# Shared-expert results added to the residual a PSUM bank at a time

### What does this kernel compute?

```python
x = x + xattn(layernorm(x), ctx_1024, ...)        # 8 x 512 x 256
h = layernorm(x)
shared_out = gelu(h @ shared_up) @ shared_down    # every row
gates = top-2 of softmax(h @ router_w)            # per row, 8 experts
routed_out = sum over e of gates[e] * (gelu(h @ routed_up[e]) @ routed_down[e])
x = x + (shared_out + routed_out + h)             # h is the normed row, x the row before it
```

### What does the change do?

The sum of a shared tile is done in two instructions, one for each PSUM bank. The first one raises the semaphore `s_y`, the second one `s_yv`, which until now counted the big routed tiles alone, from 1. In every tile but the first, the first down product waits on `s_y` before its row block 0; in shared and big tiles it waits on `s_yv` before its row block 2. The counts in the store of a shared result and in the return of routed rows are changed to match.

```diff
         def store(b):
             sp.wait_ge(s_y, b + 1)
+            sp.wait_ge(s_yv, b + 1)
             sp.dma_start(out_rows[b], acc[b % ACCS]).then_inc(s_out, 16)
...
         def give_back(t):
             pool.wait_ge(s_y, t.T + 1)
             if not t.half:
-                pool.wait_ge(s_yv, t.r + 2)
+                pool.wait_ge(s_yv, t.T + 1)
...
         def down_product(t, f):
             if f == 0:
                 if not isinstance(t.T, int) or t.T > 0:
                     pe.wait_ge(s_y, t.T)
-                if t.r is not None and (not t.half or isinstance(t.r, int) and t.r == BIG):
-
-                    pe.wait_ge(s_yv, t.r + 1)
...
                 for q in range(QT // 2 if t.half else QT):
+                    if f == 0 and q == QT // 2 and (not isinstance(t.T, int) or t.T > 0):
+
+                        pe.wait_ge(s_yv, t.T)
                     at = U * h + q * P
...
         def shared_sum(t):
             v.wait_ge(s_dn, t.c0 + t.steps)
             v.wait_ge(s_acc[t.batch], 16)
-            v.tensor_tensor(acc[t.batch % ACCS], yp, acc[t.batch % ACCS], ALU.add).then_inc(s_y, 1)
-
-        v.sem_inc(s_yv, 1)
+
+            h = QT // 2
+            to = acc[t.batch % ACCS]
+            v.tensor_tensor(to[:, 0:h], yp[:, 0:h], to[:, 0:h], ALU.add).then_inc(s_y, 1)
+            v.tensor_tensor(to[:, h:], yp[:, h:], to[:, h:], ALU.add).then_inc(s_yv, 1)
+
```

### Where does the old version spend its time?

One profiled execution on the slowest core, in us unless ns is written; L12 is line 12 of the kernel. 1 busy time (PEld: TensorE's weight loads), 2 busy tenths in 40 slices (PEclk: granted clock), 3 DMA queues, 4 the chain that ended last, 5 costly groups with the idle time before them and its releaser, 6 DMA issues. The chain is left out here.

```text
span 2219.6 us, 48819 instructions
## 1 busy us (share of the span) xinstructions
PE 2160.7 (97%) x18002; PEld 1584.8 (71%) x18002; DVE 1777.8 (80%) x2389; ACT 1349.1 (61%) x1937; POOL 338.3 (15%) x299
## 2 busy tenths in 40 slices
PE   6999999999999999999999999999999999999997
PEld 5666666666666666666666666665888899999997
DVE  7999989899899988989989898898543555566774
ACT  6675676567467566656756665564433555556774
POOL 2110000011011001001100010001473032333222
PEclk9999999999999999999999999999999999999999
DMA  7335335334433522542352362223484354455773
GB/s 263 90 116 163 92 108 177 91 94 137 136 89 111 176 85 86 161 133 86 109 169 85 111 182 89 69 69 128 170 287 134 105 152 133 123 138 147 223 227 72
DMA packets 152802, 295.14 MB, mean 133 GB/s; under 512 B 34624, under 2 KB 78528, under 8 KB 150592
## 3 DMA queue, kind: packets, MB, share of 16 engines
q1 hardware_dynamic: 134688, 261.98, 38.2%
q0 software_dynamic: 17664, 30.45, 5.8%
q10 hardware_dynamic: 288, 0.26, 0.0%
HBM read 178.82 MB, written 79.20 MB: 116 GB/s over the span
## 5 line engine op out<-in xcount | busy, mean ns | idle before, releaser
L1030 ACT ACTIVATE probs<-scores 128x1024 f32<-128x1024 f32 x512 | 503.3, 1025 | 337.6 <-PE scores L745 327.8
L871 PE MATMUL sum_ps<-probs,v_nat 128*64 128x512 f32 x2056 | 479.3, 599 | 9.4 <-DVE probs L1229 9.4
L1335 DVE TENSOR_TENSOR sums<-sums,probs 128x1024 f32<-128x1024 f32 x384 | 470.2, 1225 | 12.5
L745 PE MATMUL scores<-q_split,k_split 64*128 64x512 f32 x3072 | 416.0, 395 | 1.8 <-ACT probs L1030 1.8
L1229 DVE TENSOR_SCALAR probs<-probs 128x2048 f32<-128x2048 f32 x256 | 313.1, 1223 | 106.0 <-ACT probs L1030 104.7
L1897 PE MATMUL sum_ps<-down,hid_split 128*128 128x256 f32 x2640 | 352.8, 283 | 6.6 <-DVE acc L2043 4.6
L1897 PEld LDWEIGHTS sum_ps<-down,hid_split 128*128 128x128 f32 x2640 | 340.7, 191 | 23.9 <-issue 9.4
L1871 PE MATMUL scores<-xT,up 128*128 128x512 f32 (+1 forms) x1680 | 348.0, 349 | 0.0
L745 PEld LDWEIGHTS scores<-q_split,k_split 64*128 64x128 f32 x3072 | 284.0, 186 | 56.2 <-ACT probs L1030 5.9
L871 PEld LDWEIGHTS sum_ps<-probs,v_nat 128*64 128x64 f32 x2056 | 134.1, 136 | 240.3 <-issue 188.5
L2034 DVE TENSOR_TENSOR hid_split<-hid,hid_split 128x512 fp32r<-128x512 f32 x205 | 141.8, 692 | 195.2 <-ACT hid_split L1961 194.2
(11 more groups left out here) (226 smaller groups left out, 2172.4 us busy)
## 6 DMA issues: line engine op xcount, KB each, us to landing
k_two<-k_two SPq DMA_DIRECT2D x252, 128.0 KB, 2.3
w_all<-wpack SPq DMA_DIRECT2D x60, 512.0 KB, 4.4
raw<-L_ffn_routed_up SPq DMA_DIRECT2D x27, 1024.0 KB, 6.3
raw<-L_ffn_routed_down SPq DMA_DIRECT2D x27, 1024.0 KB, 5.8
rden<-rden_rows SPq DMA_DIRECT2D x128, 128.0 KB, 2.9
ctx_parts<-stage SPq DMA_DIRECT2D x28, 512.0 KB, 3.4
ctx_all<-ctx_parts SPq DMA_DIRECT2D x14, 1024.0 KB, 7.3
sorted_rows<-zero POOLq DMA_DIRECT2D x64, 162.5 KB, 2.5
```

What stands on the lines that cost most here:

```text
L745: last = pe.matmul(scores[j % 2][:, head], k_split[i][own, a, j * P:(j + 1) * P], q_split[i][own, m], start=n == 0, stop=n == 2)
L871: last = pe.matmul(sum_ps[64 * head:64 * head + 64, p % 2], v_nat[p // 2 % 2][:, j, cols:cols + 64], probs[:, j % PROBS, head], start=j == ...
L1030: act.activation(probs[:, j % PROBS], scores[j % 2][:], ACT.Exp, scale=float(HD) ** -0.5).then_inc(s_exp, 1)
L1335: v.tensor_tensor(to, to, probs[:, j % PROBS], ALU.add).then_inc(s_add, 1)
```

### How fast was the old version?

| what | value |
|---|---|
| time, median of 3 runs | 2219.36 us |
| lowest and highest run | 2214.92 and 2220.4 us |
| the profiled execution: its own time | 2221.24 us |
| the profiled execution: its span | 2219.6 us |
| granted TensorE clock, mean | 0.995 |
| TensorE (matmul) busy | 2160.7 us, 97% |
| VectorE busy | 1777.8 us, 80% |
| ScalarE busy | 1349.1 us, 61% |

### What did the forecast say?

The prediction took TensorE, busy for 97% of the span, to bound the kernel. Seven borders at 0.53 us give 3.7 us, so 2219.4 - 3.7 = 2215.7 us, with 2210 to 2221 us in 8 cases of 10.

### Did it help?

New time over old: 0.9984, so close to no change.

| what | before | after |
|---|---|---|
| time, median of 17 runs | 2216.1 us | 2212.64 us |
| lowest and highest run | 2212.65 and 2222.31 us | 2209.04 and 2218.34 us |
| ratio after to before, 95% interval | | 0.9984, [0.9977, 0.9992] |
| span of the profiled execution | 2219.6 us | 2209.6 us |

What follows compares the result with a forecast made beforehand.

Steps and rivals of the forecast that it cites:

- The gain at a border: Border of two shared tiles: first half-sum takes about 0.69 us, so the next down product starts 0.53 us earlier.
- Which borders count: Expert part: seven borders, from the 7 listed TensorE waits for the shared sum, at 0.53 us each give 3.7 us.
- The routed tiles have nothing to win: Big routed tiles: no wait for their weighing is listed, so the changed waits there win nothing.
- VectorE's extra 0.16 us a tile costs nothing: Shared sum in two instructions: VectorE pays 0.16 us more a tile, which its idle time takes up.
- The way to the other side: New mid-product wait stalls TensorE in 19 tiles, 0.46 us each: costs 8.7 us, time 2224.4 us; no separate chance given.
- The time itself: Whole kernel: 2215.7 us, a gain of 0.17%; within 0.3% had a chance of 0.82.

### Why was the prediction right, and where it was not?

The kernel is faster by 3.5 us (1.8 to 5.1), and the main cause is shown. Before the change, TensorE's first down product of a tile waited until VectorE had added both PSUM banks of the shared tile ahead, 1.22 us; now it starts after the first bank, 0.68 us, and VectorE adds the second bank while TensorE writes the first. With the sum still in two instructions but both awaited first, the kernel took as long as before (ratio 1.0004, [0.9994, 1.0014]) against 0.9984 for the change. The Trainium skill, "PSUM — Partial Sum Buffer", in its summary of rules, says that PSUM may be read while matmuls run if they target a different bank, with a semaphore for each bank; the trace agrees: the second half takes 0.68 us beside running matmuls, as the first does.

- **The gain at a border.** The prediction took 0.53 us from the time of a like VectorE operation, 0.69 us, against 1.22 us for the whole sum. Measured as the distance of the up products on either side of a border: 0.53 to 0.54 us less at each border behind tiles 1 to 6, and 0.63 us less at the last, where 0.1 us has another cause (below). This was right.
- **Which borders count.** It took the seven waits that the profile listed, 3.7 us, and called them nearly all of TensorE's listed waits in the expert part. From 1560 us on they are 4.6 of 6.5 us; the rest is one wait of 1.9 us for ScalarE, which stands after the change too. The seven gave 3.84 us. There are eight borders: the one behind tile 0 was in no list, yet stood at 3.12 us instead of 2.82, and gave 0.30 us. That was handed back a few products later, at the products that count the rows of each expert: the distance there grew from 3.50 to 3.86 us, while the stretch over both stayed (18.08 and 18.15 us). These products need VectorE's routing work. Counted from the up product ahead of the border, that work ended at 8.13 us before and at 8.59 us after the change, and the products began at 8.76 and 8.75 us. The work ended later mainly because two of its operations met subtractions of GpSimd and took 1.12 and 1.42 us, where the two that met one before took 1.19 and 0.95 us (alone such an operation takes 0.42 to 0.43 us). So the border that the prediction left out and this return cancelled, and that was luck.
- **The routed tiles have nothing to win.** This step missed. No wait was listed, yet the big tiles took 275.30 us instead of 275.68. The 0.38 us sits at the four places where the loop over them goes round, 0.1 us each; the entry of the loop, behind the last shared tile, holds another 0.1 us. With the routed tiles' wait alone moved to the second bank, the big tiles took 275.33 us and the border at the entry 4.54 instead of 4.63 us. With the wait in its place and a count that needs no register instruction of its own, the big tiles took 275.36 us, but the entry did not win: there a second wait stood behind the one that ended last, and the first weight load came 0.23 us after the sum, against 0.13 us after the change. The likely cause is one more instruction in TensorE's queue behind the wait that ends last, in the kernel before a register instruction; no run took away that alone, so it is not shown.
- **VectorE's extra 0.16 us a tile costs nothing.** It cost 0.06 us (0.60 and 0.68 from start to end, against 1.22), since the second half starts 0.60 us after the first, and TensorE did not wait for it.
- **The way to the other side,** a stall of 0.46 us for each wait in the middle of a product, did not come about: the kernel has 19 such waits, and 133 more of them left the products 2.82 us apart and the time at a ratio of 0.9983, [0.9973, 0.9992].
- **The time itself.** 2215.7 us was forecast and 2212.64 us measured. Nearly all of the 3.1 us between them is the starting point: the kernel before, 2219.4 us in three runs, took 2216.1 us in 17. The range of 2210 to 2221 us would have held a kernel without any gain too, so that the time lies in it says little; the distances at the borders say more.

The sum by the trace of the expert part is 4.14 us from eight borders, less 0.36 at the rank products, and 0.38 from the big tiles, 4.2 us, and 4.34 us with the small tiles, against 3.7 forecast and 3.5 timed, within the interval of 1.8 to 5.1 us. The start of tile 1, which lies ahead of the change, differs by 6.9 us among the six traces; that is more than all of it.

What is left of the wait is 2.4 us over the eight borders: 0.16 and 0.09 us at the middle borders, 0.69 and 1.18 us at the last two, where the sum itself begins late. In the changed kernel it starts 1.66 us after the up product at the last border (1737.99 to 1739.65) against 0.65 us at a middle one (1600.55 to 1601.20). At the last border VectorE first splits a piece of the next weights (0.68 us) and does four small routing instructions; no run moved them.

### What carries over to other kernels?

A wait at the border of two tiles is worth what the producer does after the first piece that the consumer can use, here 0.53 us a border: split the producer by what the consumer touches first, and let the second wait stand in the middle of the consumer, where here it was over before it was reached. Measure such a change by the distance of like instructions on the bounding engine, which repeats to 0.01 us, and not by spans, which here differ by 10 us for a gain of 4. Distances also show losses that no list of waits has, and where a gain is handed back at the next thing that is waited for.

### What did the runs show of the hardware?

- A listed wait understated its cost: a border that listed 0.46 us idle lost 0.70 us of distance, and one that listed none lost 0.30 us. Of the 0.24 us between 0.46 and 0.70, 0.16 us is overlap in the record: an up product is listed as 1.55 us long, though without a wait the next product starts after 1.39 us. The other 0.08 us lies between the start of the down product and the next up product, 1.51 us instead of 1.43.
- An operation of VectorE with both operands in SBUF was held up by one of GpSimd, and the same with one operand in PSUM was not. When the sums added the residual rows to themselves and read no PSUM bank, the first half of the first sum began at 1580.60 us, inside a GpSimd subtraction from 1580.35 to 1581.64, and took 1.59 us; at the other seven tiles it took 0.68 us. In the changed kernel, with an operand in PSUM and beside the same subtraction, it took 0.69 us:

```profile
1576.77 1.30 POOL L1800 TENSOR_TENSOR hid_split<-hid,hid_split 128x512 fp32r<-128x512 f32 x1 [0.22 <-ACT hid_split L1962]
1577.02 0.69 DVE L2047 TENSOR_TENSOR acc<-sum_ps,acc 128x512 f32<-128x512 f32 x1 [2.93 <-PE sum_ps L1898]
```

The Trainium skill, "SBUF — State Buffer", section "SBUF: two separate sides", says that a VectorE operation with two SBUF inputs and a GpSimd operation that reads SBUF exclude each other for a whole instruction. The two durations agree with it, in that the one was held up and the other was not. So do two meetings of the same routing operation, after the change (begun behind a subtraction, 1.42 us) and before it (begun ahead of one, 0.42 us, with the subtraction at 1.43 us):

```profile
1582.41 1.29 POOL L1800 TENSOR_TENSOR hid_split<-hid,hid_split 128x512 fp32r<-128x512 f32 x1 [1.53 <-ACT hid_split L1962]
1582.57 1.42 DVE L2069 TENSOR_TENSOR raw<-raw,e_less 128x256 f32<-128x256 f32 x1
...
1588.20 0.42 DVE L2065 TENSOR_TENSOR raw<-raw,e_less 128x256 f32<-128x256 f32 x1
1588.34 1.43 POOL L1799 TENSOR_TENSOR hid_split<-hid,hid_split 128x512 fp32r<-128x512 f32 x1 [1.84 <-ACT hid_split L1961]
```

The two held operations ended 0.55 and 0.29 us after the subtraction, 0.13 us less than they take alone; spans on GpSimd are rough, so no more is read from that.
